# Message coefficients of a relational graph network: broadcast by DMA loads instead of by TensorE products

## What was changed

The coefficients are kept as fp32. In stage A each group's 16 x 500 coefficients are turned by four fp32 transposes and stored to a DRAM tensor. In stages B and C, SyncE loads the 8 rows of a group and layer, broadcast over 128 partitions, in two DMAs of four rows into a double-buffered SBUF tile `coefb`; VectorE multiplies by that tile. The products with `sel`, their banks, `sel` itself and its setup, and the split into three bf16 parts are gone. The diff, cut to its core:

```diff
+        coef_dram = dram("coef_dram", [R1, E])
-        sel = sb("sel", [48, R1, 128], BF16)
-        coef3 = sb("coef3", [P, NT, 48], BF16)
-        coef3g = sb("coef3g", [P, TG, 48], BF16)
-        coeft = sb("coeft", [48, E], BF16)
+        coefg = sb("coefg", [P, TG, R1])
+        coeft = sb("coeft", [R1, GE])
+        coefb = sb("coefb", [128, 2, B1, GE])
...
 # SyncE, stage A, end of an iteration
                 store_out(last1)
+                sp.wait_ge(coef_ready, i + 1)
+                sp.dma_start(grp(coef_dram, i, GE), coeft[:, :]).then_inc(st_coef, 16)
...
+            def load_coefs(i, q, l):
+                for b in range(0, B1, TG):
+                    sp.dma_start(coefb[:, q, b:b + TG, :],
+                                 coef_dram[l * B1 + b:l * B1 + b + TG, bass.ds(i * GE, GE)].partition_broadcast(128)
+                                 ).then_inc(ld_coef[q], 16)
+
+            sp.wait_ge(st_coef, 16 * NG)
+            load_coefs(0, 0, 0)
+            load_coefs(1, 1, 0)
...
 # SyncE, stage B, end of an iteration
                 sp.dma_start(grp(own2_dram, i, GE), fo[:, :]).then_inc(st_z, 16)
                 store_out(last)
+                sp.wait_ge(dve_const, 1)
+                sp.wait_ge(m_sc, (i + 1) * B1)
+                if type(i) is int and i >= NG - 2:
+                    load_coefs(q, q, 1)
+                else:
+                    load_coefs(i + 2, q, 0)
...
 # SyncE, stage C, end of an iteration
                     reuse(sp, st_out, 16 * TG * i)
                     load_x1(i + 1, 1 - q)
+                if type(i) is not int or i < NG - 2:
+                    sp.wait_ge(dve_const, 1)
+                    sp.wait_ge(m_sc, (i + 1 + NG) * B1)
+                    load_coefs(i + 2, q, 1)
...
 # TensorE, messages
-                    if b + NQ < B1:
-                        nc.tensor.matmul(coef_bank[(b + NQ) % NQ][:, 0:GE], sel[:, l * B1 + b + NQ, :],
-                                         grp(coeft, i, GE), start=True, stop=True).then_inc(m_bc, 1)
...
 # VectorE, before stage A
-            for m in range(3):
-                own_step(v.tensor_copy(coef3[:, :, m * R1:(m + 1) * R1], coef[:, :, :]))
-                if m < 2:
-                    own_step(v.tensor_tensor(coef[:, :, :], coef[:, :, :], coef3[:, :, m * R1:(m + 1) * R1],
-                                             ALU.subtract))
...
 # VectorE, messages
                     if b == 0:
                         dve.wait_ge(m_g, m + 1)
-                    dve.wait_ge(m_bc, m * B1 + b + 1)
+                        dve.wait_ge(ld_coef[q], (k + 1 + l * uses(q)) * 32)
                     reuse(dve, m_mm, m * B1 + b + 1 - NS)
-                    v.tensor_tensor(scaled[:, b % NS, :], fe[:, q, :], coef_bank[b % NQ][:, 0:GE], ALU.mult
+                    v.tensor_tensor(scaled[:, b % NS, :], fe[:, q, :], coefb[:, q, b, :], ALU.mult
                                     ).then_inc(m_sc, 1)
```

More of the change, by code:

```diff
@@ L74, in gnn_kernel @@
         ident = sb("ident", [128, 128])
-        identb = sb("identb", [128, 128], BF16)
         no_row = sb("no_row", [P, N // P], I32)
@@ L175, in gnn_kernel @@
         D1, D2, D3, E1, E2, E3 = bank[0:6]
-        hot_bank = bank[6]
-        coef_bank = bank[5:8]
+        coef_bank = bank[6]
         rows4 = lambda b: b[0:P, :].rearrange("p (t f) -> p t f", f=D)
@@ L190, in gnn_kernel @@
         coef_now, coef_turned, coef_ready = sem("coef_now"), sem("coef_turned"), sem("coef_ready")
+        st_coef = sem("st_coef")
+        ld_coef = [sem("ld_coef0"), sem("ld_coef1")]
         tab_cleared, row_now, row_stored = sem("tab_cleared"), sem("row_now"), sem("row_stored")
@@ L222, in gnn_kernel @@
         m_t, m_g = sem("m_t"), sem("m_g")
-        m_bc, m_sc, m_mm = sem("m_bc"), sem("m_sc"), sem("m_mm")
+        m_sc, m_mm = sem("m_sc"), sem("m_mm")
         m_own, m_sum = sem("m_own"), sem("m_sum")
@@ L486, in pass_c @@
                     load_x1(i + 1, 1 - q)
-            each_group(sp, pass_c)
+                if type(i) is not int or i < NG - 2:
+                    sp.wait_ge(dve_const, 1)
+                    sp.wait_ge(m_sc, (i + 1 + NG) * B1)
+                    load_coefs(i + 2, q, 1)
+            each_group(sp, pass_c, 3)
         @block.gpsimd
@@ L507, in _ @@
                                     base=0, pattern=[[-1, 128]], channel_multiplier=1)
-            nc.gpsimd.affine_select(out=identb[:, :], in_=identb[:, :], compare_op=ALU.not_equal, fill=1.0,
-                                    base=0, pattern=[[-1, 128]], channel_multiplier=1)
             exact = dict(allow_small_or_imprecise_dtypes=True)
@@ L519, in _ @@
                                     base=-(P - 1), pattern=[[1, 128]], channel_multiplier=1).then_inc(pool_const, 1)
-            for m in range(3):
[L521 to L527, removed]
+            pool.wait_ge(pool_const, 1)
             nc.gpsimd.affine_select(out=take[:, 2:2 + BLK], in_=take[:, 2:2 + BLK], compare_op=ALU.not_equal,
@@ L761, in dense @@
                     affine(fd2[:, :], D3[:, 0:GE], 1, d_yn2T, n, d_t2)
-            act.wait_ge(pool_const, 5)
+            act.wait_ge(pool_const, 2)
             for n_, x_ in enumerate(START):
@@ L807, in pass_a @@
                     elif (kind, j) == ("L", 7):
-                        bring(grp(coeft, i, GE).rearrange("p (t e) -> p t e", e=P),
-                              hot_bank[0:48, :].bitcast(BF16).rearrange("p (t e) -> p t e", e=128)[:, 0:TG, 0:P],
-                              coef_turned, n, coef_ready, ACT.Copy)
+                        reuse(act, st_coef, 16 * i)
+                        bring(coeft[:, :], coef_bank[0:R1, 0:GE], coef_turned, n, coef_ready, ACT.Copy)
             for j in range(9):
@@ L862, in _ @@
             pe.reg_mov(pe_reg, 0)
-            pe.wait_ge(pool_const, 5)
+            pe.wait_ge(pool_const, 2)
             pe.wait_ge(idx_split, 1)
@@ L987, in pass_a @@
                         pe.wait_ge(coef_now, n)
-                        turned = hot_bank[0:48, :].bitcast(BF16)
                         for t_ in range(TG):
-                            t = nc.tensor.transpose(turned[:, t_ * 128:t_ * 128 + P], coef3g[:, t_, :], identb[0:P, 0:P])
+                            t = nc.tensor.transpose(coef_bank[0:R1, t_ * P:(t_ + 1) * P], coefg[:, t_, :], ident[0:P, 0:P])
                         t.then_inc(coef_turned, 1)
@@ L1074, in own_step @@
                 dve.wait_ge(prep, steps[0])
-            for t in (ident, identb, anti):
+            for t in (ident, anti):
                 v.memset(t[:, :], 0.0)
-            v.memset(sel[:, :, :], 0.0)
             v.memset(anti_t[:, :], 0.0)
@@ L1322, in pass_a @@
                         reuse(dve, coef_turned, i)
-                        v.tensor_copy(coef3g[:, :, :], coef3[:, bass.ds(i * TG, TG), :]).then_inc(coef_now, 1)
+                        v.tensor_copy(coefg[:, :, :], coef[:, bass.ds(i * TG, TG), :]).then_inc(coef_now, 1)
             each_group(dve, pass_a)
```

## The program it belongs to

```python
def _rgcn_layer(x, src, dst, et, weight, comp, root, bias):
    W = jnp.einsum('rb,bio->rio', comp, weight)        # 8 bases -> 16 relations
    xW = jnp.einsum('ni,rio->nro', x, W)
    m = xW[src, et]
    seg = et * N + dst
    cnt = jax.ops.segment_sum(jnp.ones((src.shape[0],), x.dtype), seg, num_segments=R * N)
    norm = 1.0 / jnp.maximum(cnt, 1.0)
    m = m * norm[seg][:, None]
    agg = jax.ops.segment_sum(m, dst, num_segments=N)
    return agg + x @ root + bias

h = jnp.maximum(_layernorm(x, axis=-1), 0.0)
x = x + _L0_gnn_ref(h, L0_gnn_Ws, L0_gnn_bs, edge_index, edge_type_5)
h = jnp.maximum(_layernorm(x, axis=-1), 0.0)
x = x + _L1_gnn_ref(h, edge_index, edge_type_16, ...)   # two _rgcn_layers, each + layer norm + leaky ReLU
```

## Baseline

| what | value |
|---|---|
| time, median of 3 runs | 1764.05 us (1756.74 to 1766.07) |
| the profiled execution's own time / its span | 1756.17 us / 1754.3 us |
| granted TensorE clock, mean of the span | 0.882 |
| busy over the span: PE, DVE, ACT, POOL | 1363.2 (78%), 1254.6 (72%), 946.1 (54%), 930.1 us (53%) |
| stage B, 897 to 1359 us: PE, DVE busy; clock; DMA share, GB/s | 436.19, 339.92 us of 462; 0.96; 0.29, 84 |
| stage C, 1359 to 1754 us: PE, DVE busy; clock; DMA share, GB/s | 328.48, 237.91 us of 395; 0.95; 0.22, 59 |
| DMA moved in all | 173.73 MB, mean 99 GB/s |

### Profiler output for the unedited kernel

How to read it: one execution, slowest core, us unless ns; L and a number is a source line. 1 busy time by engine, 2 the same in 40 slices (tenths; PEclk the granted TensorE clock), 3 DMA queues, 4 the chain that set the end, 5 groups by cost and what they waited for, 6 DMA issues and landing times.

```text
span 1754.3 us, 27335 instructions
## 1 busy us (share of the span) xinstructions
PE 1363.2 (78%) x6282; PEld 853.2 (49%) x6282; DVE 1254.6 (72%) x3418; ACT 946.1 (54%) x3701; POOL 930.1 (53%) x892
## 2 busy tenths in 40 slices
PE   1666677377777777777769999999995988888985
PEld 1656566366666666666634554555542333333332
DVE  5777777677888888777747878878773565656664
ACT  1666666388888888888835555555551111221111
POOL 7554544666667766766332323223203466566664
PEclk9888888588888888888879999999996899999998
DMA  4345443355555555555322323233222122222221
GB/s 107 74 92 97 88 92 79 76 149 150 152 151 153 150 152 151 150 151 150 118 75 82 99 84 99 86 91 98 85 75 71 52 60 63 63 68 67 52 68 40
DMA packets 182962, 173.73 MB, mean 99 GB/s; under 512 B 45477, under 2 KB 150416, under 8 KB 182914
## 3 DMA queue, kind: packets, MB, share of 16 engines
q1 hardware_dynamic: 136514, 140.98, 28.1%
q0 software_dynamic: 46400, 32.22, 8.7%
HBM read 96.00 MB, written 77.05 MB: 99 GB/s over the span
## 4 chain that ended last, share of the span: by engine, by line
PE 44%; DVE 17%; issue 12%; ACT 11%; DMA 8%; POOL 4%; SPq 3%; DVEq 1%; POOLq 0%; ACTq 0%
PE bank L1015 18%; PE bank L874 7%; PE bank L890 6%; PE bank L1018 5%; DMA et5b<-in_et 5%; PE bank L879 4%; ACT sq_d L717 3%; DMA gat<-tab,nowidx 3%; POOL out L683 2%; ACT ne L726 2%; ACT nd L726 2%; POOL gat L652 2%; DVE st_d L1123 2%; ACT fd L738 2%; PE bank L884 1%
## 5 line engine op out<-in xcount | busy, mean ns | idle before, releaser
L1015 PE MATMUL bank<-scaled,wt 128*128 128x500 f32 x800 | 427.1, 627 | 17.0 <-DVE scaled L1349 17.0
L874 PE MATMUL bank<-ident,nd 125*128 125x125 f32 x1200 | 235.4, 332 | 198.3 <-DVE nd L1144 177.4
L534 POOL DMA_INDIRECT gat<-in_x,nowidx x200 | 255.3, 1276 | 137.4 <-DVE x1e L1311 84.8
L1349 DVE TENSOR_TENSOR scaled<-fe,bank 128x500 f32<-128x500 f32 x400 | 259.6, 670 | 75.1 <-PE bank L1018 60.3
L652 POOL DMA_INDIRECT gat<-tab,nowidx x200 | 243.8, 1219 | 91.9 <-issue 47.0
L874 PEld LDWEIGHTS bank<-ident,nd 125*128 125x128 f32 x1200 | 162.8, 169 | 249.3 <-DVE nd L1144 135.4
L717 ACT ACTIVATE sq_d<-bank 125x128 bf16<-125x128 f32 x800 | 208.5, 274 | 136.4 <-PE bank L890 136.4
L726 ACT ACTIVATE nd<-xin,mv_d 125x128 f32<-125x128 f32 x400 | 163.9, 482 | 107.0 <-DVE mv_d L1139 107.0
L738 ACT ACTIVATE fd<-bank,ln 128x500 f32<-128x500 f32 x200 | 151.8, 759 | 74.6 <-PE bank L874 72.8
L1149 DVE SCALAR_TENSOR_TENSOR zd<-fd 128x500 f32<-128x500 f32 x200 | 135.0, 675 | 73.4 <-ACT fd L738 72.8
L683 POOL DMA_INDIRECT out<-x1b,nowout x100 | 121.7, 1217 | 116.0 <-issue 109.7
(11 more groups left out here) (153 smaller groups left out, 2439.1 us busy)
## 6 DMA issues: line engine op xcount, KB each, us to landing
xin<-in_x SPq DMA_DIRECT2D x100, 250.0 KB
out<-outr SPq DMA_DIRECT2D x100, 250.0 KB
tab<-ne SPq DMA_DIRECT2D x50, 250.0 KB
tab<-ye SPq DMA_DIRECT2D x50, 250.0 KB
own_dram<-fo SPq DMA_DIRECT2D x50, 250.0 KB, 2.4
own<-own_dram SPq DMA_DIRECT2D x50, 250.0 KB, 5.5
dstb<-in_dst_ext SPq DMA_DIRECT2D x25, 250.5 KB, 4.4
et5b<-in_et SPq DMA_DIRECT2D x25, 250.0 KB, 8.9
```

Of the source, the lines that this page charges most:

```text
L534: pool.indirect_dma_start(out=gat[:, q, j, :], out_offset=None, in_=x, in_offset=bass.IndirectOffsetOnAxis(ap=nowidx[:, q, j:j + 1], axis= ...
L874: t = nc.tensor.transpose(b[:, j * P:(j + 1) * P], rows[:, j, :], ident[0:P, 0:P])
L1015: nc.tensor.matmul(E1[:, 0:GE], wt[:, l, 1 + b, :], scaled[:, b % NS, :], start=(b == 0), stop=(b == B1 - 1)).then_inc(m_mm, 1)
L1349: v.tensor_tensor(scaled[:, b % NS, :], fe[:, q, :], coef_bank[b % NQ][:, 0:GE], ALU.mult).then_inc(m_sc, 1)
```

## On the chip

New time over old: 1.178, so slower.

The changed kernel takes 2071.66 us (median of 4 runs, 2068.7 to 2083.72) against 1760.39 us for the kernel before beside it: a ratio of 1.178, 95% interval 1.1716 to 1.1844. The profiled execution after has a span of 2068.9 us.

A forecast was written before the change was run, and what follows sets the result against it. The prediction took stage B as bound by TensorE before the change, then stalled by late coefficient loads. It summed 1764 + 189 (stage B) + 35 (stage C) - 8 (setup) = 1980 us, range 1860 to 2120.

The forecast's parts named there:

- Main cause: Stage B: coefficient loads issued about when needed make the period about 25 us instead of 16.8, +189 us.
- Landing: Stage B: 2.55 MB at about 250 GB/s takes 10 us, plus 2 us to start; a stall of about 9.7 us.
- What follows the landing: Stage B: what follows the first scaling takes 13.5 us and loses some product time, work partly done during the stall.
- perhaps 2 us: Stage B: product time lost from the 13.5 us that follow a group's first scaling.
- The clock: Stage B: a TensorE clock falling in the gaps could add more time; no size given.
- Stage C: Load issued 11.4 us ahead against 12 us, colliding with row gathers; saved products nearly pay; +35 us.
- The saved products: 400 spreading products removed, 147.8 us of TensorE time: about 74 us in stage B and 74 us in stage C.
- the case of loads that land in time: Stage B gives back most of its 74 us, stage C a part: about 1670 us; faster by over 0.5% given 0.07.
- The setup: Dropping five VectorE splitting steps and the selector setup saves perhaps 8 us.

## Looking back

### Why the prediction was right, and which of its terms were too small

- **Main cause, right.** The kernel went from 1760 to 2072 us because in stage B (layer l = 0) the coefficient loads are issued when their data are needed. VectorE stands 11.7 to 13.6 us in 21 groups and 8 to 9 us in the last two until 2.05 MB have landed, 282 us in all (for 71 us of them, in six groups, the profile names no releaser). The same loads issued an iteration earlier take this wait away: the whole kernel comes to 1766 us and the period of stage B, the time from one group to the next, falls from 28.8 to 15.2 us. The same loads at their place, with VectorE reading a tile loaded once in place of them, give 1760 us. Neither bandwidth nor the loss of the spreading products explains stage B.
- **Landing, too early in the forecast.** The forecast had the load land 13 us behind the iteration's last VectorE result, from 2.55 MB at 250 GB/s plus 2 us. It landed after 16.0 us. The peak rate was there (313 to 373 GB/s), but 3.07 MB passed in that time: the 250 KB load of the own rows, issued right behind, and row gathers shared the engines, and the burst ends at some 125 GB/s. Halving the load moved the landing by 3.8 us. This term is the larger miss, 3 us a group.
- **What follows the landing, too short in the forecast.** The forecast's 8.2 us a group, a stall of 9.7 us less the saved products, leaves 12.0 us here (its own "perhaps 2 us" would leave 11.5). It took 12.8 us, against 11.9 us with early loads. Both terms together make 28.8 us a period in place of 25, and 273.5 us in stage B in place of 189; that is 84.5 of the 92 us by which the forecast of 1980 us fell short.
- **The clock, named and left unpriced.** It does fall. The windows view of the changed kernel, one iteration (the wait, then the products behind it, then the rest; the number ahead of the last two of a line is the granted clock):

```profile
1104.40:1116.50 12.10, 0.00 (x0) 0.00 (x0) 0.73 (x2) 1.97 (x10) 3.53 (x3) 0.54 0.77 241
1116.50:1122.00 5.50, 5.50 (x7) 2.52 (x8) 4.54 (x10) 0.00 (x0) 0.00 (x0) 0.50 0.06 17
1122.00:1129.40 7.40, 7.40 (x37) 4.70 (x37) 4.88 (x10) 3.66 (x8) 0.00 (x0) 0.97 0.17 57
```

  TensorE stands idle for 12.1 us, works 5.5 us at 0.50, that is at 1.2 GHz, and then at 0.97. The Trainium skill (TensorE: Matmul & The Clock Gate, Part 1: The HAM clock gate) describes these two levels, half rate after idleness and full rate after sustained work; the trace agrees with its 0.50 and 0.97. A run in the last section shows the clock falling without idleness, which that description does not cover. The price is small here, and it accounts for all of the 0.9 us by which what follows the landing is longer than with early loads. In iterations with 0.50 over the first 6 us behind the landing it takes 13.2 to 13.7 us. With 1.00 it takes 11.9 us: in two iterations of a run in which unread fp32 products filled most of TensorE's gap, and in all iterations with early loads. Over 23 groups the 0.9 us make 21 us. With no running loads stage B takes 402.7 us; that, the 282 us of waiting and these 21 us make 706 of the 711 us.
- **Stage C, too small in the forecast, half right in cause.** For stage C (layer l = 1) the forecast was 35 us, from loads landing slightly late and from a collision with row gathers. It was 48.5 us, and the collision is 46 of it: loads that nobody reads bring stage C to 474.8 us, against 428.5 without running loads. VectorE hardly waits ahead of its scalings there (7.6 us in the stage); TensorE waits 130.4 us for gathers, 47.5 before. A gather's median landing in stage C went from 3.9 to 7.7 us. Issuing the gathers an iteration earlier takes stage C with early loads from 478.9 to 386.2 us, though they land no faster (7.1 us). The Trainium skill (DMA: Bandwidth & Descriptors, Queues, rings and completion order) says that each DMA engine takes turns between its queues packet by packet; gathers from GpSimd's queue that land later, beside loads on SyncE's queue, agree with it, and no run here shows the turns themselves.
- **The saved products, priced too high.** The forecast counted 74 us of the products that spread the coefficients in each stage (73.0 and 74.8 us in the trace) and put the case of loads that land in time at 1670 us. With no running loads at all, the first two groups' coefficients being used for every group, the kernel took 1719 us: stage B gave back 35 us, and at 15.2 us a period TensorE waits for VectorE and ScalarE in places. Stage C gave nothing. It is paced by the scatter of a group's output rows, the gather of a later group's source rows and their transposes on TensorE (the kernel before, with its gathers issued earlier, takes 384.0 us there in place of 426.0), and TensorE with less to do waits longer, 81.3 us in place of 47.5, and behind a wait runs slower (four products in 3.54 us in place of 1.84). How much of it the clock costs is not shown. With loads that land in time in stage B the kernel took 1766 us, since the collision in stage C stays.
- **The setup, consistent.** The forecast was 8 us less; the profiles show 7.4. Since the same stretch lies between 878.8 and 903.7 us in the later variants of the changed kernel, this is not shown.

What stays open: what TensorE's clock costs in stage C, and why the kernel before keeps it up there (0.93, against 0.87 with no running loads). With five unread products a group put in the place of the eight spreading products, and no running loads, it was 0.89 and stage C took 455.0 us.

The version that beats both kernels issues the loads of stages B and C an iteration earlier and the gathers of stage C an iteration earlier: 1682.49 us, 0.9533 of the kernel before. Most of that gain does not come from the broadcast by DMA: early gathers alone take the kernel before to 1716.96 us.

### What to carry to other kernels

When work moves from an engine to a DMA, read from the timeline when the load is issued and when its data are first read, before counting what the engine saves; put the load ahead of everything in its queue that waits for the end of the iteration. Then look for transfers that already sit on the chain, as the gathers here: a load that has slack still delays them, and here the remedy was to issue them earlier. And price a removed product only up to the next limit of its stage.

### What the runs showed of the hardware that was not expected

The granted clock fell while TensorE was busy. With 50 unread 48x128 by 48x500 bf16 products a group in stage B of the changed kernel, put where TensorE waits for the first scaled tile, TensorE was busy throughout. The windows view shows the clock at 1.00 at their start and at half of that before their end:

```profile
1126.40:1130.00 3.60, 3.60 (x19) 1.61 (x19) 0.00 (x0) 2.10 (x10) 2.94 (x3) 1.00 0.94 274
1130.00:1134.00 4.00, 4.00 (x14) 1.57 (x13) 0.00 (x0) 0.00 (x0) 0.69 (x1) 0.66 1.04 254
1134.00:1137.00 3.00, 3.00 (x8) 1.04 (x7) 0.00 (x0) 0.00 (x0) 0.00 (x0) 0.50 0.92 209
```

The 50 products took 16.3 us in this group. A fill of 22 halves of 128-row fp32 products in the same place ran 9.6 us at 1.00. Which property of the products makes the difference was not tried.
